# Loading two attention contexts in quarters, spread over eight tiles, in a fused attention and FFN kernel

### Which function is being tuned?

```python
x = x + _L0_xattn_ref(_layernorm(x), ctx_2048)
x = x + _L0_ffn_ref(_layernorm(x), ...)
x = x + _L1_xattn_ref(_layernorm(x), ctx_2048, mask_BxS2_bk0)
x = x + _L1_ffn_ref(_layernorm(x), ...)

def _L1_xattn_ref(hidden_states, memory_tokens, memory_mask):
    scores = jnp.einsum('bsd,bmd->bsm', hidden_states, memory_tokens) * scale
    scores = jnp.where(memory_mask[:, None, :], scores, neg_inf)
    attn = jax.nn.softmax(scores, axis=-1)
    readout = jnp.einsum('bsm,bmd->bsd', attn, memory_tokens)
    return jnp.where(valid_b[:, None, None], readout, jnp.zeros_like(readout))
```

### What was edited?

The contexts of batches 2 and 3 are loaded in quarters: half of one layout at a time, 0.5 MB. Behind the turning transfers of each of tiles 0 to 3 comes a quarter of batch 2, behind those of tiles 4 to 7 one of batch 3. Before, both layouts came whole behind tiles 1 and 5. Each quarter waits only until the part it overwrites is converted, and has a semaphore of its own; ScalarE's conversion of a part waits for that quarter alone. The contexts of batches 0 and 1 are loaded whole as before.

```diff
@@ semaphores
         ctx2_in = [sem("ctx2_in0"), sem("ctx2_in1")]
+        ctx2_part = [sem(f"ctx2_part{i}") for i in range(TPB)]
@@ block.sync
+            def ctx2_load_part(e, i):
+
+                t, kk = i // 2, i % 2 * 2
+                sp.wait_ge(c_cv_first if e == 2 else c_cv_lo, i + 1)
+                src = (ctx_t, ctx_n)[t][e].rearrange("(k p) m -> p k m", p=P)
+                sp.dma_start(ctx_raw[e % 2][:, t, kk:kk + 2, :], src[:, kk:kk + 2, :]).then_inc(ctx2_part[i], 16)
+
             def ctx2_load(e):
-                if e == 2:
-                    sp.wait_ge(c_cv_first, TPB)
-                if e == 3:
-                    sp.wait_ge(c_cv_lo, TPB)
                 for t, src in enumerate((ctx_t, ctx_n)):
                     sp.dma_start(ctx_raw[e % 2][:, t, :, :], src[e].rearrange("(k p) m -> p k m", p=P)).then_inc(ctx2_in[e % 2], 16)
@@ the loop over tiles in block.sync
                 c_p_turn(k)
                 if k < NT - 3:
                     c_x_turn(k + 3)
-                if k in (1, 5):
-                    ctx2_load(2 + k // 5)
+                if k < 2 * TPB:
+                    ctx2_load_part(2 + k // TPB, k % TPB)
@@ block.scalar
             def context_high_parts(e, i):
                 t, kk = i // 2, i % 2 * 2
-                act.wait_ge(ctx2_in[e % 2], 32 * (e // 2) + 32)
+                if e < 2:
+                    act.wait_ge(ctx2_in[e], 32)
+                else:
+                    act.wait_ge(ctx2_part[i], 16 * (e - 1))
```

### Where does the old version spend its time?

The page is one execution under the profiler, slowest core; times in us unless marked ns, Lnnn a source line. Parts: engine busy times, 40 slices in busy tenths (PEclk is TensorE's granted clock), DMA queues, the critical chain, the costliest instruction groups (busy, mean ns, idle before and its releaser), DMA issues.

```text
span 715.3 us, 12360 instructions
## 1 busy us (share of the span) xinstructions
PE 648.5 (91%) x4055; PEld 375.9 (53%) x4086; DVE 585.4 (82%) x1331; ACT 471.1 (66%) x965; POOL 363.6 (51%) x277
## 2 busy tenths in 40 slices
PE   1689799999999999998898999897999999999996
PEld 0366466757666666753343444453554555544543
DVE  6889899999998987367785984687898888888875
ACT  3747467766776556377775851566877888778734
POOL 2022132322232413167764741059899999899970
PEclk9999999999999999999998999999999999999999
DMA  8981323333331322717999851355466665665621
GB/s 206 240 279 23 82 89 89 100 93 102 78 110 23 111 68 67 250 23 200 301 296 253 192 122 30 59 89 75 91 127 122 121 129 103 129 135 109 112 60 45
DMA packets 173131, 88.21 MB, mean 123 GB/s; under 512 B 150547, under 2 KB 152595, under 8 KB 172053
## 3 DMA queue, kind: packets, MB, share of 16 engines
q1 hardware_dynamic: 167188, 71.94, 44.5%
q10 hardware_dynamic: 3408, 11.27, 4.9%
q0 software_dynamic: 2480, 4.33, 3.4%
HBM read 51.20 MB, written 4.19 MB: 77 GB/s over the span
## 4 chain that ended last, share of the span: by engine, by line
PE 32%; DVE 30%; ACT 12%; issue 12%; POOL 6%; DMA 6%; DVEq 0%; POOLq 0%; ACTq 0%; SPq 0%
PE ps L1829 7%; PE ps L1734 7%; PE ps L1811 6%; DMA arena<-arena 5%; PE ps L1749 4%; DVE y_sm L1557 4%; PE ps L1887 3%; DVE X L1143 3%; DVE arena L1234 2%; POOL arena L559 2%; POOL arena L560 2%; DVE ps L1517 2%; ACT arena L924 2%; PE ps L1686 2%; ACT arena L907 2%
## 5 line engine op out<-in xcount | busy, mean ns | idle before, releaser
L1734 PE MATMUL ps<-arena 128*128 128x256 f16 x1408 | 161.3, 274 | 10.7 <-DVE arena L1234 5.6
L1734 PEld LDWEIGHTS ps<-arena 128*128 128x128 f16 x1408 | 136.2, 98 | 37.0 <-DVE arena L1234 9.1
L487 POOL TENSOR_TENSOR arena<-arena 128x256 f16<-128x256 f32 x88 | 57.7, 675 | 182.0 <-ACT arena L662 181.5
L1887 PE MATMUL ps<-arena 128*128 128x512 bf16 x486 | 115.6, 380 | 7.5 <-ACT arena L876 4.0
L559 POOL TENSOR_TENSOR arena<-arena 128x1024 f32<-128x1024 f32 x44 | 103.8, 2359 | 31.5 <-DVE arena L1531 28.2
L560 POOL TENSOR_TENSOR arena<-arena 128x1024 f32<-128x1024 f32 x44 | 104.0, 2363 | 0.0
L1887 PEld LDWEIGHTS ps<-arena 128*128 128x128 bf16 x512 | 47.8, 98 | 64.9 <-DVE arena L1523 8.0
L1749 PE MATMUL ps<-arena 128*128 128x512 f16 x352 | 78.6, 379 | 3.6 <-POOL arena L487 3.5
L655 ACT ACTIVATE arena<-ps,gs 128x256 f32<-128x256 f32 x88 | 40.7, 466 | 51.8 <-PE ps L1734 51.7
L1829 PE MATMUL ps<-arena 128*128 128x512 f16 x256 | 60.4, 392 | 8.9 <-DMA arena<-arena 6.3
L1959 PE MATMUL ps<-arena 128*128 128x512 bf16 x251 | 59.1, 379 | 2.0 <-ACT arena L954 1.8
(11 more groups left out here) (167 smaller groups left out, 1207.8 us busy)
## 6 DMA issues: line engine op xcount, KB each, us to landing
arena<-in_ctx_t SPq DMA_DIRECT2D x7, 1024.0 KB, 6.1
arena<-in_wg_t SPq DMA_DIRECT2D x16, 256.0 KB, 3.8
arena<-in_wu_t SPq DMA_DIRECT2D x16, 256.0 KB, 4.3
arena<-in_wd_t SPq DMA_DIRECT2D x16, 256.0 KB, 5.1
arena<-in_ctx_n SPq DMA_DIRECT2D x4, 1024.0 KB, 11.2
arena<-in_wu_t ACTq DMA_DIRECT2D x4, 1024.0 KB, 6.3
arena<-in_wd_t ACTq DMA_DIRECT2D x4, 1024.0 KB, 5.9
out_x<-X SPq DMA_DIRECT2D x16, 256.0 KB, 2.4
```

The costliest lines, as they stand in the source:

```text
L487: nc.gpsimd.tensor_tensor(hl[:, c, at:at + 2 * P], b_h[n % 4], hh[:, c, at:at + 2 * P], ALU.subtract).then_inc(b_hl_r, 1)
L1734: last = M(bank(n % 2)[:, 2 * P * i:2 * P * i + 2 * P], W[:, b, c * P:c * P + P], part[:, b, at:at + 2 * P], start=(b == 0 and part is xhT ...
L1887: last = M(bank(2 * (n % 2) + i), d_qT[u][:, b, :], W[:, b, D * n:D * n + D], start=(b == 0), stop=(b == KD - 1))
```

### What were the times without the change?

| | |
|---|---|
| time, median of 3 runs | 713.45 us (713.23 to 714.6) |
| span of the profiled execution | 715.3 us (this execution was profiled, not timed; it is the row to read the positions by) |
| busy in the span: TensorE, VectorE, ScalarE, GpSimd | 91%, 82%, 66%, 51% |
| granted TensorE clock, mean of the span | 0.990 |
| 334 to 350 us: TensorE busy 13.97 of 16.00 us | DMA 251 GB/s |
| 350 to 366 us: TensorE busy 15.04 of 16.00 us | DMA 254 GB/s |
| 371 to 382.3 us: TensorE busy 7.78 of 11.30 us, clock 0.94 | DMA 282 GB/s |
| 382.3 to 389 us: TensorE busy 6.70 of 6.70 us, clock 0.59 | DMA 269 GB/s |
| 410 to 446 us: TensorE busy 35.87 of 36.00 us, clock 1.00 | DMA 80 GB/s |

### Faster or slower?

About level: a run takes 0.37% less time than it did.

The changed kernel takes 711.21 us (median, 708.65 to 716.12), the kernel before, measured beside it, 713.87 us (711.51 to 717.38). The ratio is 0.9963, 95% interval 0.9947 to 0.9979: faster by 2.6 us, with 1.5 to 3.8 inside the interval. The forecast was 6.2 us faster.

What follows compares the result with a forecast made beforehand. TensorE was taken to set the third stage's pace; of 3.5 + 2.8 us of waits and 2.9 us of slow clock, 9.2 us in all, two thirds, 6.2 us, were to go: 707.3 us, range 703.8 to 712.5.

Steps and rivals of the forecast that it cites:

- The cause of the gain: SyncE's queue, third stage: behind each whole context, issuing a turning takes 5.29 or 5.41 us, once 3.44, against 1.33 undisturbed.
- the 9.2 us that were called removable: Third stage's readouts: 3.5 + 2.8 us of waits for turned rows and 2.9 us of slow clock could go.
- two thirds of the removable time were to be gained: Third stage: of the 9.2 us removable, 6.2 us are gained and should reach the kernel's end.
- The reason given for the discount: SyncE's queue is busy without a pause up to tile 8, its total unchanged, so not all 9.2 us are gained.
- The slow clock: Readout behind tile 6's last turning: 6.33 us instead of 3.45 at a low granted clock, 2.9 us removable.
- The bound of about 7 us from tile 8: Tile 8's turning, issued at 388.23 for a readout at 398.97, lets the stage move up about 7 us at most.
- The way to the other side: Waits of about 1 us before each of eight readouts, slow clock stays, weight chunk late: 716 us; slower 0.12.

### Why was the prediction right in direction and wrong in size?

**The cause of the gain.** Two loads of 1 MB, issued together behind tiles 1 and 5, held up the turning transfers behind them in the same queue; TensorE then waited for turned rows of the probabilities. Spreading them in quarters over eight tiles makes the kernel 2.6 us faster (ratio 0.9963, 0.9947 to 0.9979). This step of the prediction was right: in the first trace of the kernel before the second turning behind each pair of loads took 5.3 and 5.4 us to issue, in the two traces of the changed kernel no turning between 330 and 395 us took more than 2.5 and 3.2, and the readouts of tiles 2 and 6 no longer wait. That the place and not the size of a load does it was measured: with the same quarters back to back in the old places the kernel took 713.0 us, ratio 1.0011 (0.9986 to 1.0036). Whether the shared queue or the shared DMA engines make the turnings late was not separated: no run issued the context loads from another engine's queue.

The Trainium skill, "DMA: Bandwidth & Descriptors", section "Issuing engines are not separate DMA queues", says that transfers started by different engines run on the same 16 DMA engines and interleave. The trace without the context loads fits this: the turnings of the probabilities, issued by SyncE, took up to 6.2 (high rows) and 7.7 us (low rows) to land while ScalarE's weight loads ran beside them, and 2.4 and 2.5 us each time from 412 us on, when no such load was issued any more.

**The step that failed: the 9.2 us that were called removable.** They were read from one execution of the kernel before: 6.3 us of waits and 2.9 us for one readout at a low clock. That execution had a span of 715.3 us, about 717.2 us by time, 3.3 above the median. A second trace of the same kernel, of an execution of 711.95 us, had 3.8 us of waits and the readout behind them at full speed. With no loads of batches 2 and 3 at all the kernel took 707.66 us, ratio 0.9916 (0.9894 to 0.9939): the whole removable cost is 6.0 us (4.4 to 7.6), not 9.2. The forecast gain of 6.2 us was that of a kernel without these loads.

**The second step that failed: two thirds of the removable time were to be gained.** 2.6 of 6.0 us are under a half. The quarters cost 6.0 - 2.6 = 3.4 us themselves. (Two thirds of 9.2 are 6.1 us; the prediction wrote 6.2.) Two thirds of 6.0 would have been 4.0 us, so of the 3.6 us between forecast and result the first step makes about 2.1 and this one 1.4, and the 1.4 us alone are not clear of the two intervals. The reason given for the discount was right, that the queue has no pause up to tile 8 and the bytes through it are unchanged; the size was too small. What it looks like in the profile, 333 to 393 us: the turning transfers of SyncE, their count and the median us to landing. Without the loads, in the second trace of before, and in the first of the changed kernel:

```profile
arena<-arena SPq DMA_TRANSPOSE x36, 4.8
```

```profile
arena<-arena SPq DMA_TRANSPOSE x34, 5.4
```

```profile
arena<-arena SPq DMA_TRANSPOSE x35, 6.0
```

and the least, median and greatest landing of all that SyncE issued there, in the second trace of before and in the first of the changed kernel:

```profile
DMA to landing us min/median/max: 2.5/5.6/12.3
```

```profile
DMA to landing us min/median/max: 3.3/6.1/8.0
```

These last two lines count the context loads too; the turnings alone have the same greatest values, 12.3 and 8.0 us, and 12.9 and 8.9 in the other trace of each kernel. The turnings of the probabilities, on which the readouts wait, show the cost best: their medians (high rows, low rows) are 3.2 and 2.5 us without the context loads, 5.5 to 6.8 and 5.6 to 5.7 in the kernel before, 7.0 and 6.2 in both traces of the changed one. The change trades a few very late transfers for a small lateness of all. Two traces of the changed kernel show what is left of it on TensorE: its readout stage took 104.9 and 105.4 us where its matmuls need 102.8, with waits of 1.0 us in one and 0.9 + 1.3 us in the other, at tiles 4 and 8. In the kernel before it took 109.0 and 112.3 us, of which 1.7 and 2.7 are a readout at a low clock. Without the context loads no block behind the first waits for anything. The excess over the matmuls, 2.1 and 2.6 us, would be most of the 3.4 us; the rest lies within the intervals.

**The slow clock: counted as removable, but it moves.** The forecast took back 2.9 us from a readout of 6.33 us behind the longest wait. (In the same view a readout at full speed behind a wait has 3.63 us and not 3.45, so it cost 2.7 us.) In the traces the clock falls behind pauses of TensorE, in some executions and not in others. The stage's first readout stands behind a pause of 2.7 to 3.7 us in each of the eight traces and took 3.61 us in four of them, 5.30 in three and 6.28 in one. With the two long waits of the kernel before's first trace (2.7 us, then full speed; 3.5 us, then 6.33) five blocks of ten were slow behind such a pause. None was slow behind the shorter waits of this stage, which reach 2.4 us. The fourth stage opens with a slow stretch in six of the eight traces. There the second trace of the changed kernel has a mean granted clock of 0.89 over 30 us, so that part of them ran at 1.2 GHz in place of 2.4, and the second trace of before 1.00. These two executions took 711.98 and 711.95 us, though the changed one's readout stage was 3.6 us shorter. So one slow stretch in one trace cannot be booked whole to the load in front of it: in the second trace of before the same readout waited 1.9 us and ran at full speed. The Trainium skill, "TensorE: Matmul & The Clock Gate", section "What's actually happening", says of a kernel's start that the number of matmuls at the low clock is run-variable; these traces show the same at pauses within a kernel.

**The bound of about 7 us from tile 8: met, but by two errors that cancel.** The prediction said that tile 8's turning, issued at 388.23 us and landing some 4 us later, would let the stage move up by about 7 us at most. From the first trace of before to the first of the changed kernel tile 8's readout did move up by 6.9 us, from 398.81 to 391.93 in the timelines, and in both traces of the changed kernel it waits, for 1.0 and 1.3 us. But the turning was issued 4.0 us earlier, at 384.20, and took about 7.7 us and not 4. That the number came out is luck. The profile puts these waits down to a conversion by GpSimd; that they are for the turning is inferred from the program, as the part of the context converted there is not used by this readout.

**The way to the other side** was small waits in front of all readouts, a slow clock that stays, and 716 us. Small waits did come, in two places, and no more than 2.2 us of them in a trace. Nearest to it, though not clear of the noise, came half of the change: with batch 2 alone in quarters and batch 3 loaded whole the kernel took 715.77 us, ratio 1.003 (1.000 to 1.006).

**Not settled: why the halves don't add up.** Batch 3 alone in quarters gave 1.000 (0.9971 to 1.0028), batch 2 alone 1.003, both together 0.9963. At the lower ends of the two intervals the halves would give 0.997, so nearly the whole. With batch 3 alone its trace no longer has the wait at tile 6's readout, and still the time is that of before. In the trace with batch 2 alone, the scores of tiles 6 and 7 waited 2.4 and 1.3 us for rows that were turned before the whole load of batch 3 was issued, which in the changed kernel's traces they hardly did. So the gain is not the sum of the two waits taken away; what decides it was not found.

### What carries over to other kernels?

Judge how much a wait is worth by several executions, or by a run without the transfer blamed for it: one trace whose span lies above the median can overstate it, here 9.2 us for 6.0. Spreading loads over a transfer queue that is busy all the time takes away the long waits, but the bytes still make each transfer a little later; here 3.4 of 6.0 us stayed. Slow-clock time behind a pause differs between executions, so it enters a forecast with a chance, not as a sum.

### What did the runs show of the hardware?

- The second turning transfer behind 2 MB of loads in one queue took 3.5 to 5.5 us to issue in place of about 1.3, whether the 2 MB were two loads (5.29 and 5.41 us) or four (3.49 and 4.58 us), each pair from one trace.
- The same block of 16 matmuls took 3.61, 5.30 or 6.28 us in different executions, behind pauses that do not order them: 3.61 behind 2.7 to 3.4 us, 5.30 behind 2.7 to 3.0, 6.28 behind 3.7.
- Turning transfers of the probabilities landed in 2.4 to 2.5 us where no loads ran beside them (the kernel without context loads, from 412 us on), and in the changed kernel in 7.0 and 6.2 us (medians, high and low rows) with a load of 0.5 MB in their own queue and one of 1 MB in ScalarE's in most tiles.
- A pause of 1.8 us behind one of 1.3 us, at the opening of the fourth stage, was enough for the low clock in the second trace of the changed kernel: its next 8 matmuls took 3.60 us, and 1.90 in the second trace of before, behind the same pauses.
